# Turns of a permutation moved ahead of a loop, and dummy matmuls in TensorE's waits

### Which function is being tuned?

```python
u = user_table[uid]
cur = concat([mat_table[mid], cat_table[cat]], axis=1)
hist = concat([mat_table[historical_mid], cat_table[historical_cat]], axis=2)
comb = concat([cur_e, hist, cur_e - hist, cur_e * hist], axis=2)
h = sigmoid(comb @ lau_w1 + lau_b1)
h = sigmoid(h @ lau_w2 + lau_b2)
aw = (h @ lau_w3 + lau_b3)[..., 0]
scores = softmax(where(mask == 1, aw, NEG)) * mask
lau = einsum('bt,bte->be', scores, hist)
hmean = einsum('bt,bte->be', mask, hist) / sum(mask, axis=1)
x = concat([u, cur, lau, hmean], axis=-1)
x = _bn(x, bn0_g, bn0_b)
x = leaky_relu(_bn(x @ mlp_w1 + mlp_b1, bn1_g, bn1_b), 0.1)
x = leaky_relu(_bn(x @ mlp_w2 + mlp_b2, bn2_g, bn2_b), 0.1)
return x @ mlp_w3 + mlp_b3
```

### What was edited?

The 16 transposes that make `perm_t` and their copies move from ticks 1 to 5 to a place in front of the branch that chooses the loop. The users' matmul and copy move from ticks 5 and 6 to behind the current items' matmuls, in front of the loop; the users' normalization moves from ticks 9 to 11 to ticks 4 to 6. `hold` issues matmuls whose results nobody reads, each of 512 columns in bf16: 8 in front of the first spread, and 5, 6, 7, 8, 8 and 3 in the last ticks and the dense part. Four additions of the output layer become one.

```diff
+        def hold(pe, bank, count):
+            for _ in range(count):
+                pe.matmul(bank[:, :], perm_t[:, 0, 0:P], perm_t[:, 0, :], start=True, stop=True)
...
                     mlp1(pe, 0, (1,))
                     mlp1(pe, 1, (0,))
+                    pe.wait_ge(hist_taken, quarters)
+                    hold(pe, ps_hist, 5)
...
                     wait(pe, pooled_taken, z.n)
+                    if isinstance(z.n, int) and z.n == 0:
+                        pe.wait_ge(user_ready, 1)
...
                     mlp1(pe, 3, (0, 1))
+                    hold(pe, ps_hist, 6)
             def then(t):
-                if t == 5:
-                    pe.wait_ge(user_gathered, 16 * C)
-                    pe.wait_ge(levels_ready, 1)
-                    for c in range(C):
-                        last = pe.matmul(ps_pool[0:E, :], user_tok[:, c, :], perm[:, c, :], ...)
-                    last.then_inc(user_flipped, 1)
-                if 1 <= t <= 4:
-                    wait(pe, perm_taken, t - 1)
-                    for c in range(C):
-                        last = pe.transpose(ps_slots[:, c * P:(c + 1) * P], perm[:, c, (t - 1) * P:t * P], ident[:, :])
-                    last.then_inc(perm_turned, 1)
-                if t == 7:
-                    pe.wait_ge(user_ready, 1)
-                    pe.wait_ge(perm_taken, 4)
...
             pe.wait_ge(params_ready, 1)
+            pe.wait_ge(perm_taken, 4)
             for m in range(M1):
                 last = pe.matmul(ps_z1[1][m][:, :], w_cur[:, m * P:(m + 1) * P], cur_t[:, :], start=True, stop=True)
                 last.then_inc(shared_done, 1)
+            pe.wait_ge(user_gathered, 16 * C)
+            pe.wait_ge(levels_ready, 1)
+            for c in range(C):
+                last = pe.matmul(ps_pool[0:E, :], user_tok[:, c, :], perm[:, c, :], start=(c == 0), stop=(c == C - 1))
+            last.then_inc(user_flipped, 1)
...
             pe.transpose(ps_soft[0:1, 0:P], excess[:, :], ident[:, :]).then_inc(most_flipped, 1)
+            pe.wait_ge(perm_first, 1)
+            pe.wait_ge(perm_rest, C - 1)
+            for a in range(4):
+                for c in range(C):
+                    last = pe.transpose(ps_z1[a // 2][a % 2][:, c * P:(c + 1) * P], perm[:, c, a * P:(a + 1) * P],
+                                        ident[:, :])
+                last.then_inc(perm_turned, 1)
             pe.wait_ge(most_ready, 1)
             with pe.If(pe.value_load(most[0:1, 0:1], min_val=0, max_val=T + P) > P):
...
             with pe.Else():
+                pe.wait_ge(perm_taken, 4)
+                pe.wait_ge(biases_ready, 3)
+                hold(pe, ps_z2, 8)
                 pe.wait_ge(tok_ready, 1)
-                pe.wait_ge(perm_first, 1)
                 for kind in (1, 0):
                     spread(pe, ps_z1[0][kind], kind, GROUPS[0], sorted_window)
                 flip_own(pe)
...
                 mlp1(pe, m, range(2, 4)).then_inc(mlp1_done, 1)
+            hold(pe, ps_hist, 7)
...
             mlp2(3, 1).then_inc(mlp2_done, 1)
+            hold(pe, ps_z1[0][0], 8)
             for k in range(2):
                 pe.wait_ge(x2_ready, k + 1)
                 ...
                 last.then_inc(mlp3_done, 1)
+                hold(pe, ps_z1[0][0], (8, 3)[k])
...
             act.wait_ge(setup_done, M1)
+            act.wait_ge(user_flipped, 1)
+            act.wait_ge(vec, 1)
+            act.activation(user_t[0:E, :], ps_pool[0:E, :], ACT.Copy).then_inc(user_ready, 1)
...
-                if isinstance(t.q, int) and t.q == 10:
+                if isinstance(t.q, int) and t.q == 5:
                     std(act, 0, 2, 1)
...
+            for a in range(4):
+                act.wait_ge(perm_turned, a + 1)
+                act.activation(perm_t[:, a, :], ps_z1[a // 2][a % 2][:, :], ACT.Copy).then_inc(perm_taken, 1)
             act.wait_ge(biases_ready, 3)
...
-                if isinstance(t.q, int) and t.q == 9:
+                if isinstance(t.q, int) and t.q == 4:
                     dve.wait_ge(user_ready, 1)
                     moments(dve, own_chain, 0, [user_t[:, :], cur_t[:, :]])
-                if isinstance(t.q, int) and t.q == 11:
+                if isinstance(t.q, int) and t.q == 6:
                     dve.wait_ge(loaded_mlp, LOADED_MLP)
                     norm_inputs(dve, own_chain, 0, [user_t[:, :], cur_t[:, :]])
...
-            for a in range(4):
-                cols = slice(a * NOUT, (a + 1) * NOUT)
-                chain(dve.tensor_tensor(half_out[:, a, :], ps_out[0][:, cols], mb3[:, :], ALU.add), a < 3)
+            chain(dve.tensor_tensor(half_out[:, :, :], ps_out[0][:, 0:4 * NOUT].rearrange("p (a n) -> p a n", a=4),
+                                    mb3[:, :].rearrange("p (a n) -> p a n", a=1).broadcast_to([P, 4, NOUT]), ALU.add))
```

More of the change, by code:

```diff
@@ L708, in tick @@
                     mlp1(pe, 3, (0, 1))
+                    hold(pe, ps_hist, 6)
             def then(t):
-                if t == 5:
-                    pe.wait_ge(user_gathered, 16 * C)
-                    pe.wait_ge(levels_ready, 1)
-                    for c in range(C):
-                        last = pe.matmul(ps_pool[0:E, :], user_tok[:, c, :], perm[:, c, :],
-                                         start=(c == 0), stop=(c == C - 1))
-                    last.then_inc(user_flipped, 1)
-                if 1 <= t <= 4:
-                    wait(pe, perm_taken, t - 1)
-                    for c in range(C):
-                        last = pe.transpose(ps_slots[:, c * P:(c + 1) * P], perm[:, c, (t - 1) * P:t * P], ident[:, :])
-                    last.then_inc(perm_turned, 1)
-                if t == 7:
-                    pe.wait_ge(user_ready, 1)
-                    pe.wait_ge(perm_taken, 4)
                 if plan.halves == 1 and t == SPREAD[1]:
@@ L957, in then @@
             def then(t):
[L958 to L964, removed]
                 if plan.halves == 1 and t == SPREAD[1] + 1:
```

### Where does the old version spend its time?

The page is one execution under the profiler, slowest core; times in us unless marked ns, Lnnn a source line. Parts: engine busy times, 40 slices in busy tenths (PEclk is TensorE's granted clock), DMA queues, the critical chain, the costliest instruction groups (busy, mean ns, idle before and its releaser), DMA issues.

```text
span 829.0 us, 20493 instructions
## 1 busy us (share of the span) xinstructions
PE 781.4 (94%) x7279; PEld 618.9 (75%) x7279; DVE 629.9 (76%) x2167; ACT 445.1 (54%) x1475; POOL 583.7 (70%) x666
## 2 busy tenths in 40 slices
PE   3469989999999999999999999999999999999985
PEld 2257767788788788788788788888788887778732
DVE  6598999866877777777877877777777877777545
ACT  5225555634655565555655555555555556666622
POOL 6577777777777777777777777777777777777300
PEclk9989999999999999999999999999999999999998
DMA  7323332223543333233333333333633333232100
GB/s 173 48 35 40 38 40 38 38 33 41 36 45 39 39 37 37 38 36 41 39 41 39 41 40 40 40 35 34 36 41 41 40 41 41 39 41 27 16 1 1
DMA packets 43930, 32.90 MB, mean 40 GB/s; under 512 B 15917, under 2 KB 33453, under 8 KB 43821
## 3 DMA queue, kind: packets, MB, share of 16 engines
q0 software_dynamic: 19072, 19.57, 25.3%
q1 hardware_dynamic: 24605, 11.53, 5.8%
q10 hardware_dynamic: 144, 0.41, 0.1%
HBM read 31.33 MB, written 0.14 MB: 38 GB/s over the span
## 4 chain that ended last, share of the span: by engine, by line
PE 87%; DVE 7%; issue 2%; ACT 2%; DMA 1%; POOL 1%; SPq 0%; DVEq 0%; ACTq 0%
PE ps_z L635 26%; PE ps_z L679 21%; PE ps_hist L692 19%; PE ps_hist L661 7%; PE ps_soft L647 5%; PE ps_pool L670 4%; PE ps_z L599 2%; PE ps_z L611 1%; DVE one_hot L1200 1%; DVE w_row L1229 1%; DMA hist<-in_L_rec_mat_table,idx_ring 1%; POOL hist L498 1%; PE ps_pool L686 1%; DMA tok_raw<-in_r_historical_cat 1%; ACT t L900 0%
## 5 line engine op out<-in xcount | busy, mean ns | idle before, releaser
L498 POOL DMA_INDIRECT hist<-in_L_rec_mat_table,idx_ring x416 | 401.0, 964 | 133.4 <-issue 126.5
L900 ACT ACTIVATE t<-ps_z,z_bias 128x102 f32<-128x102 f32 (+12 forms) x1024 | 257.6, 363 | 197.2 <-PE ps_z L635 197.2
L635 PE MATMUL ps_z<-hist_t,w_row 128*128 128x102 f32 (+12 forms) x2048 | 250.7, 275 | 2.2 <-issue 2.2
L635 PEld LDWEIGHTS ps_z<-hist_t,w_row 128*128 128x128 f32 x2048 | 238.8, 192 | 4.0 <-issue 3.7
L1200 DVE TENSOR_SCALAR one_hot<-cat_rows,cat_id 125x256 bf16<-125x256 f16 (+1 forms) x1024 | 214.9, 298 | 5.1 <-DMA cat_rows<-cat_slots 5.1
L1229 DVE SCALAR_TENSOR_TENSOR w_row<-w_raw,cur_t,ps_z 128x256 f32<-128x256 f32 x512 | 210.7, 471 | 0.0
L692 PEld LDWEIGHTS ps_hist<-cat_part,one_hot 125*128 125x128 bf16 x1984 | 168.9, 99 | 47.9 <-issue 43.7
L679 PE MATMUL ps_z<-t,w_sb 128*128 128x403 f32 (+3 forms) x512 | 203.4, 520 | 0.0
L498 POOL DMA_INDIRECT hist<-in_L_rec_cat_table,idx_ring x168 | 162.5, 967 | 51.2 <-issue 51.2
L692 PE MATMUL ps_hist<-cat_part,one_hot 125*128 125x192 bf16 x1984 | 186.1, 247 | 6.4 <-DVE one_hot L1200 3.3
L1175 DVE TENSOR_REDUCE hist<-ps_hist 128x128 f32<-128x384 f32 (+1 forms) x128 | 69.6, 544 | 115.2 <-PE ps_hist L692 114.9
(11 more groups left out here) (170 smaller groups left out, 354.8 us busy)
## 6 DMA issues: line engine op xcount, KB each, us to landing
cat_rows<-cat_slots SPq DMA_DIRECT2D x32, 250.0 KB
hist<-in_L_rec_mat_table,idx_ring POOLq DMA_INDIRECT x416, 3.4
hist<-in_L_rec_cat_table,idx_ring POOLq DMA_INDIRECT x168, 2.7
mw<-in_L_rec_mlp_w SPq DMA_DIRECT2D x1, 768.0 KB, 5.8
w_raw<-in_L_rec_lau_w SPq DMA_DIRECT2D x1, 512.0 KB, 5.5
mw<-in_L_rec_mlp_w SPq DMA_DIRECT2D x1, 512.0 KB, 6.8
tok_raw<-in_r_mask ACTq DMA_DIRECT2D x1, 400.0 KB, 3.2
tok_raw<-in_r_historical_mid SPq DMA_DIRECT2D x1, 400.0 KB, 4.1
```

What stands on the lines that cost most here:

```text
L498: pool.indirect_dma_start(dst, None, table[:, :], bass.IndirectOffsetOnAxis(idx, axis=0)).then_inc(done, 16)
L635: last = pe.matmul(ps_z1[0][m][:, at:at + width], w_row[:, z.two, g, m * P:(m + 1) * P], hist_t[:, z.pair, g, first:first + width], start= ...
L900: last = act.activation(t1[:, z.two, m, at:at + width], ps_z1[0][m][:, at:at + width], ACT.Tanh, scale=0.5, bias=z1_bias[:, m, bass.ds(z.r ...
```

### How long did it take before?

| what | before |
|---|---|
| median of three runs | 838.64 us |
| the profiled execution | 830.85 us, span 829.0 us |
| PE busy | 781.4 us (94%) |
| DVE busy | 629.9 us (76%) |
| ACT busy | 445.1 us (54%) |
| POOL busy | 583.7 us (70%) |
| gathers in the loop (L498) | 416 + 168, 3.4 and 2.7 us from issue to landing |
| PE in the chain that ended last | 87% |
| granted TensorE clock, 40 to 50 us | 0.76 |
| granted TensorE clock, 50 to 60 us | 0.90 |
| granted TensorE clock, 820 to 829 us | 0.69 |

### What was expected?

TensorE and, close behind, GpSimd's gathers were taken to bound the dense loop. 2 us gained there, about 1 us lost and 0.8 us regained in the tail, nothing from the merged addition: about 2 us less, 836.5 us, range 830 to 841.5.

### Did it help?

The kernel needs nearly the same time, 0.48% less.

| what | before | after |
|---|---|---|
| median of 21 runs each | 838.92 us (832.45 to 842.11) | 833.49 us (831.86 to 834.83) |
| ratio, 95% interval | | 0.9952 (0.9932 to 0.9971) |
| the profiled execution | 830.85 us, span 829.0 us | 833.20 us, span 831.4 us |

The kernel is 0.48% faster. Yet the profile after is 2.4 us *longer* than the profile before. The times after form one narrow group.

A forecast was written before the change was run, and what follows sets the result against it.

The forecast's parts named there:

- the term for the tail: After the loop, in first dense and output layers: about 1 us lost to dummies, about 0.8 us regained by full clock.
- about 1 us lost: First dense layer: six dummies of some 0.2 us between early and late matmuls, where TensorE itself bounds, cost about 1 us.
- about 0.8 us back: Output layer, last half: full clock takes about 1 us instead of 1.87 us, giving about 0.8 us back.
- The prediction had the sign of trouble in hand: Three runs of the kernel before lay 6 us apart; the prediction gave this as reason for its range.
- Two limits close together, TensorE and GpSimd's gathers: Dense loop: 584 gathers without a gap end near 779 us; TensorE can gain about 2 us before waiting for them.
- The gain of the moved work: Loop: turns and users' matmuls, 5.6 us in all, leave TensorE's path; 2 us counted because the gathers stay put.
- The rival: Before the slots' spread: eight dummies (1.7 us or more) delay all 584 gathers; with tail's loss 841 us; no separate chance.
- slower as feared: Whole kernel: the strongest way to a slower time, eight dummies delaying the gathers plus the tail's loss, gives 841 us.

### Why was the prediction right or wrong?

The prediction said 836.5 us, 830 to 841.5 us, most likely a small gain; measured were 833.49 us against 838.92 us, a ratio of 0.9952 (0.9932 to 0.9971). The time and the direction were right, the account of them in its main term was not: the gain came from a term that had been put at nearly nothing, and the gain that had been counted on was lost again. That the number came out is luck.

**The main cause.** In most of its executions (50 of the 66 on record took over 837 us) the kernel before ran its first dense layer at half clock, and the dummy matmuls in the last ticks and the dense part stop that. One of these executions was profiled (839.45 us); for the others the mean clock, where it is on record, points to the same: 0.977 to 0.986, against 0.989 to 0.991 in executions below 835 us. The profile has the granted clock at 0.53 in the mean over 14 us, and the first dense layer takes 18.34 us instead of 12.04 us; from the loop's last first-layer matmuls to the end it is 51.29 us, against 45.81 us after the change. With those dummies alone, and nothing moved, the kernel took 833.85 us, ratio 0.9941 (0.9919 to 0.9963), all of ten runs at 836.1 us or below. Five of them in one wait, for the last unit's attention weights, were enough for 833.79 us, ratio 0.9948 (0.992 to 0.9975).

**The step that failed** is the term for the tail: "about 1 us lost" for the dummies in the first dense layer and "about 0.8 us back" in the output layer, nearly nothing in sum. It was read from a profile whose dense part ran at full clock until its last few microseconds. Against that execution it is about right: the stretch grew from 45.28 to 45.81 us. Against a usual execution it is 5.48 us less. The prediction had the sign of trouble in hand, the three times of before 6 us apart (832.75, 838.64, 839.04 us), but used them only to widen its range. It did not ask to which of them the profile, of an execution of 830.85 us, belonged.

**Two limits close together, TensorE and GpSimd's gathers: right.** After the change the chain of waits runs through the gathers for 67% of the span, and TensorE waits for them twice late in the loop, 0.41 and 1.28 us. How close they are shows in the kernel before: one of its profiles has the chain through TensorE for 87%, a second, of 832.74 us, through the gathers for 67%.

**The gain of the moved work, counted as 2 us: about right, somewhat low, and then lost.** From the first gather to the loop's last first-layer matmuls it took 745.46 to 748.23 us in the three profiles with the work moved, and 748.79 to 750.65 us in the five without, 3.0 us less in the mean. By medians the moved work and the merged addition, put on top of the dense dummies, gave 2.63 us.

**The rival, dummies in front of the spread that delay the first gather: it came true, and was priced too low.** The prediction gave the eight 1.7 us or more; in the profile after they took 3.57 us, for the clock was at half (0.50 from 30 to 34 us), one every 0.43 us. The first gather moved from 34.93 to 38.12 us. Without these eight the change took 831.22 us, ratio 0.991 (0.9876 to 0.9945). That did not make the kernel slower as feared, since the dense part gave back more.

**The sum, by medians.** Dense dummies on the kernel before: 839.58 to 833.85 us, 5.73 us less. The moved work and the merged addition on top: to 831.22 us, 2.63 us less. The eight front dummies on top: to 833.49 us, 2.27 us more (this last step compares medians from two separate comparisons). Together 6.1 us less, where 5.43 us were measured.

### What carries over to other kernels?

When the times of a kernel fall into two groups, first find out which group the profile is from, by its own time and its mean granted clock; here the profile of the rarer group hid the largest cost. Dummy matmuls paid here in a wait that is longer than they are, with TensorE's own work on the path behind it: five in the wait for the attention weights cost nothing and saved 5 us. Eight in front of the spread ran at half clock, past the end of the wait, and delayed 584 gathers behind it. GpSimd works on these without a gap, so that most of the delay came through to the end: without the eight the first gather started 2.66 us earlier and the median was 2.27 us lower.

### What was not expected?

- The same code, with 9.71 us of TensorE work in the 12 us ahead of the first dense layer, goes on at full clock in one execution and at half in the next: a first dense layer of 12.04 or 18.34 us. In windows of 2 us the clock inside the cold stretch is 0.50, one of its two levels, 1.2 of 2.4 GHz.
- At the spread it is not plain what the clock follows. The kernel before waits over 8 us there and runs the spread's 64 matmuls at full clock (granted 1.00 from 20 to 40 us). The kernel after has 16 turns on TensorE at 22.19 to 25.44 us and then finds the clock at 0.50 from 30 to 34 us. The turns are not the reason by themselves: with the same turns and no dummies one kernel has 1.00 from 20 to 40 us, and with the turns and all dummies but the eight it is 0.50 from 30 to 35 us.
- TensorE starts nothing between 26.11 us, when the last input of the dummies is there, and 30.09 us. This wait of some 4 us in front of the loop stays open; it was not tried without the branch.
